# Last chunk's old-state product placed after its gates, both bank pairs from block 1, two norms centred by a product, and the block count in three pieces

## What was changed

Four things, all in the second layer:

- The last chunk's product of the old state (`gruw[:, 1, 2P:3P]` with `zT`) follows directly on its gates, into the side bank. VectorE's `mid` of that chunk runs between the first two turned blocks and ScalarE's `new` before the first block, where before the product stood in block 0 and `mid` ended, with `new`, behind block 0's work. The last chunk's norm, logits, counts and table rows move up by about one block.
- `ALONE` is 1 instead of 3, so that blocks use both pairs of banks in turn from block 1.
- The norms of chunks 0 and 1 in front of the second experts are centred by a product with the centring matrix `cmat` in a bank of their own; the product of the mean and VectorE's subtraction fall away. The turned rows of these two chunks also get their own bank, and ScalarE copies them before the router's exponent. Several tasks stand at other steps.
- `route_starts`, thirteen small operations of VectorE on one partition, is cut into three parts at three steps, the last one with the block list behind the last step of the loop.

```diff
--- before.py
+++ after.py
@@ -139,40 +139,43 @@
 MAIN_PE = {
     (0, 0): [("spread", 3)], (0, 1): [("spread", 4)], (0, 2): [("spread", 5)], (0, 3): [("turned", 1)], (0, 4): [("spread", 6), ("gates", 0, 1)],
     (0, 5): [("spread", 7)], (0, 6): [("spread", 8)], (0, 7): [("turned", 2)], (0, 9): [("mid", 0, 1)], (1, 7): [("gates", 0, 2)],
-    (1, 10): [("mid", 0, 2)], (2, 1): [("turned", 3)], (2, 9): [("turned", 4)], (2, 10): [("turned", 5), ("gates", 1, 0)], (3, 3): [("mid", 1, 0)],
-    (3, 10): [("turned", 6)], (4, 0): [("turned", 7)], (4, 4): [("turned", 8), ("mean", 3, 0)], (4, 7): [("var", 3, 0)], (4, 10): [("logits", 3)],
-    (5, 1): [("ztok", 0)], (5, 3): [("prefix", 0)], (6, 0): [("gates", 1, 1)], (6, 2): [("mid", 1, 1)], (6, 8): [("mean", 3, 1)],
-    (7, 0): [("var", 3, 1)], (7, 4): [("logits", 4)], (7, 5): [("ztok", 1)], (7, 7): [("prefix", 1)]}
+    (1, 10): [("mid", 0, 2)], (2, 3): [("turned", 3)], (2, 9): [("turned", 4)], (2, 10): [("turned", 5), ("gates", 1, 0)], (3, 3): [("mid", 1, 0)],
+    (3, 10): [("turned", 6)], (4, 0): [("turned", 7)], (4, 4): [("turned", 8)], (4, 5): [("mean", 3, 0)], (4, 7): [("var", 3, 0)], (5, 0): [("logits", 3), ("ztok", 0)],
+    (5, 4): [("prefix", 0)], (6, 0): [("gates", 1, 1)], (6, 2): [("mid", 1, 1)], (6, 9): [("mean", 3, 1)],
+    (7, 0): [("var", 3, 1)], (7, 5): [("logits", 4), ("ztok", 1)], (7, 9): [("prefix", 1)]}
 MAIN_DVE = {
-    (0, 0): [("blend", 0, 0)], (0, 4): [("add", 0, 0)], (1, 0): [("mid", 0, 1)], (1, 4): [("blend", 0, 1)], (1, 6): [("add", 0, 1)],
+    (0, 2): [("blend", 0, 0)], (0, 5): [("add", 0, 0)], (1, 0): [("mid", 0, 1)], (1, 4): [("blend", 0, 1)], (1, 6): [("add", 0, 1)],
     (1, 7): [("top", 1)], (2, 0): [("share", 1)], (2, 1): [("rest", 1, 0)], (2, 2): [("rest", 1, 1)], (2, 4): [("mid", 0, 2)],
     (2, 6): [("blend", 0, 2)], (2, 7): [("add", 0, 2)], (2, 10): [("top", 2)], (3, 3): [("share", 2)], (3, 4): [("rest", 2, 0)],
-    (3, 8): [("mid", 1, 0)], (3, 10): [("rest", 2, 1)], (4, 1): [("blend", 1, 0)], (4, 4): [("add", 1, 0)], (4, 8): [("center", 3, 0)],
-    (5, 0): [("scale", 3, 0)], (5, 3): [("scores", 3), ("ranks", 3), ("picks", 3)], (5, 5): [("weights", 3)], (5, 7): [("slots", 3)], 
-    (6, 5): [("mid", 1, 1)], (6, 7): [("blend", 1, 1)], (6, 9): [("add", 1, 1)], (7, 1): [("center", 3, 1)], (7, 5): [("scale", 3, 1)],
-    (7, 8): [("scores", 4), ("ranks", 4), ("picks", 4)], (7, 10): [("weights", 4)], (8, 1): [("slots", 4)], (8, 3): [("starts", 0)], (8, 6): [("list", 0)]}
+    (3, 8): [("mid", 1, 0)], (3, 10): [("rest", 2, 1)], (4, 1): [("blend", 1, 0)], (4, 4): [("add", 1, 0)],
+    (4, 10): [("scale", 3, 0)], (5, 2): [("scores", 3), ("ranks", 3), ("picks", 3)], (5, 4): [("weights", 3)], (5, 6): [("slots", 3)], 
+    (6, 5): [("mid", 1, 1)], (6, 7): [("blend", 1, 1)], (6, 9): [("add", 1, 1)], (7, 4): [("scale", 3, 1)],
+    (7, 7): [("scores", 4), ("ranks", 4), ("picks", 4)], (7, 9): [("weights", 4)], (8, 0): [("slots", 4)], (8, 4): [("starts", 0)], (8, 6): [("starts", 1)],
+    (8, 10): [("starts", 2), ("list", 0)]}
 MAIN_ACT = [
     ("spread", 3), ("spread", 4), ("spread", 5), ("turned", 1), ("spread", 6), ("spread", 7), ("gates", 0, 1), ("spread", 8), ("new", 0, 1),
     ("turned", 2), ("gates", 0, 2), ("factor", 1), ("part", 1, 0), ("part", 1, 1), ("part", 1, 2), ("turned", 3), ("new", 0, 2), ("turned", 4),
     ("factor", 2), ("support", 0), ("gates", 1, 0), ("part", 2, 0), ("turned", 5), ("part", 2, 1), ("new", 1, 0), ("part", 2, 2), ("table",),
-    ("turned", 6), ("turned", 7), ("turned", 8), ("center", 3, 0), ("var", 3, 0), ("rank", 3), ("ztok", 0), ("support", 1), ("table", "tanh"),
-    ("gates", 1, 1), ("new", 1, 1), ("table",), ("center", 3, 1), ("var", 3, 1), ("rank", 4), ("ztok", 1)]
-PRE_ACT = [("support", 2), ("gates", 1, 2)]
-PRE_DVE = [("mid_r", 1, 2)]
-PE1A = {0: [("mid", 1, 2)], 6: [("logits", 5)]}
-PE1B = {2: [("mean", 3, 2)], 3: [("var", 3, 2)], 7: [("prefix", 2)], 8: [("ztok", 2)], 10: [("xtok", 0)], 11: [("xtok", 1)], 12: [("xtok", 2)]}
-ACT1A = {0: [("new", 1, 2)], 4: [("table",)], 7: [("table", "tanh")]}
-ACT1B = {2: [("center", 3, 2)], 4: [("var", 3, 2), ("table", "silu")], 7: [("rank", 5), ("table", "silu")], 8: [("ztok", 2)],
-         10: [("xtok", 0)], 11: [("xtok", 1)], 12: [("xtok", 2)]}
-DVE1A = {0: [("mid_n", 1, 2)], 1: [("blend", 1, 2), ("add", 1, 2)]}
-DVE1B = {2: [("center", 3, 2)], 4: [("scale", 3, 2)], 6: [("scores", 5), ("ranks", 5), ("picks", 5)], 7: [("weights", 5)], 8: [("slots", 5)],
-         9: [("order",)], 10: [("list", 1)]}
-ALONE = 3
+    ("turned", 6), ("turned", 7), ("turned", 8), ("center", 3, 0), ("var", 3, 0), ("ztok", 0), ("rank", 3), ("support", 1), ("table", "tanh"),
+    ("gates", 1, 1), ("new", 1, 1), ("table",), ("center", 3, 1), ("var", 3, 1), ("ztok", 1), ("rank", 4)]
+PRE_ACT = [("support", 2), ("gates", 1, 2), ("new", 1, 2)]
+PE1A = {2: [("mean", 3, 2)], 3: [("var", 3, 2)], 5: [("logits", 5)]}
+PE1B = {6: [("prefix", 2)], 7: [("ztok", 2)], 9: [("xtok", 0)], 10: [("xtok", 1)], 11: [("xtok", 2)]}
+ACT1A = {3: [("table",)], 6: [("table", "tanh")]}
+ACT1B = {2: [("center", 3, 2)], 3: [("var", 3, 2), ("table", "silu")], 6: [("rank", 5), ("table", "silu")], 7: [("ztok", 2)],
+         9: [("xtok", 0)], 10: [("xtok", 1)], 11: [("xtok", 2)]}
+DVE1A = {0: [("blend", 1, 2), ("add", 1, 2)]}
+DVE1B = {2: [("center", 3, 2)], 3: [("scale", 3, 2)], 4: [("spans",)], 5: [("scores", 5), ("ranks", 5), ("picks", 5)], 6: [("weights", 5)], 7: [("slots", 5)],
+         8: [("order",)], 9: [("list", 1)]}
+ALONE = 1
 CONSTS1 = 15
 KEEP = LATE - E
-DVE1B.setdefault(5, []).append(("spans",))
 DVE_PLACE = {b - 1: b for b in range(NB - KEEP, NB)}
 SENDS = {5: [(t, j) for t in tiles(C - 1) for j in range(2)]}
+
+
+def centred(l, c):
+    return l == 3 and c < C - 1
 
 
 def pair(b):
@@ -340,12 +343,21 @@
         B_ACC = bk[5]
         B_F = [bk[4], bk[7], bk[6]]
         B_MROW, B_RDEN = bk[7], bk[4]
+        B_XC, B_TOK = bk[2], bk[1]
         GRU_BANK = [[[bk[1], bk[2], bk[3], bk[1]]] * C] * 2
         B_H1, B_H3 = [bk[6], bk[1]], [bk[7], bk[2]]
         B_X, B_HT, B_Y = bk[4], bk[5], bk[3]
 
         def ln_bank(l, c):
             return B_SIDE
+
+        def ln_means(n):
+
+            return sum(not centred(*key) for key in LN_ORDER[:n + 1])
+
+        def token_bank(name, c):
+
+            return B_TOK if (name, c) in (("htok", 0), ("htok", 1)) else B_SIDE
 
         def ln_buffers(l, c):
 
@@ -628,6 +640,8 @@
             def ln_square(l, c):
                 n = LN_AT[l, c]
                 xc, y, _ = ln_buffers(l, c)
+                if centred(l, c):
+                    xc = B_XC[:, 0:width(c)]
                 at(act, "ln_xc", n + 1)
                 at(act, "ln_z", n - 1)
                 nc.scalar.activation(y, xc, ACT.Square).then_inc(s["ln_sq"], 1)
@@ -866,7 +880,7 @@
 
                 at(act, f"{name}_ps", n + 1)
                 k = len(tiles(c))
-                read = B_SIDE[:, 0:k * P].rearrange("p (t d) -> p t d", t=k)
+                read = token_bank(name, n % C)[:, 0:k * P].rearrange("p (t d) -> p t d", t=k)
                 if name == "xtok":
                     nc.scalar.copy(x3tok[:, c * 4:c * 4 + k, :], read).then_inc(s["xtok_set"], 1)
                 else:
@@ -987,6 +1001,9 @@
             def ln_mean(l, c):
                 n, w = LN_AT[l, c], width(c)
                 at(pe, ["", "x1_ready", "x2_ready", "x3_ready"][l], c + 1)
+                if centred(l, c):
+                    nc.tensor.matmul(B_XC[:, 0:w], cmat[:, :], xT[:, cols(c)], start=True, stop=True).then_inc(s["ln_xc"], 1)
+                    return
                 take_side("ln_xc", n + 1)
                 nc.tensor.matmul(ln_bank(l, c)[:, 0:w], meanw[:, 0:1].to_broadcast([P, P]), xT[:, cols(c)],
                                  start=True, stop=True).then_inc(s["ln_mean"], 1)
@@ -1236,6 +1253,7 @@
                     at(pe, "es_set", c + 1)
                     at(pe, "x_edge", C)
                     at(pe, "x3_ready", c)
+                    at(pe, "htok_set", C + c)
                 hz = zT[:, cols(c)]
                 for b, i in ((b_r, 0), (b_z, 1)):
                     nc.tensor.matmul(b[:, 0:w], gruw[:, 0, i * P:(i + 1) * P], src, start=True, stop=False)
@@ -1248,12 +1266,15 @@
                 b_r, b_z, b_ni, _ = GRU_BANK[1][C - 1]
                 at(pe, "gru_in", 112 + 32)
                 at(pe, "x3_ready", C - 1)
+                at(pe, "htok_set", C + C - 1)
                 for b, i in ((b_r, 0), (b_z, 1)):
                     nc.tensor.matmul(b[:, 0:w], gruw[:, 1, i * P:(i + 1) * P], hz, start=True, stop=False)
                 at(pe, "es_set", C)
                 for b, i in ((b_r, 0), (b_z, 1)):
                     nc.tensor.matmul(b[:, 0:w], gruw[:, 0, i * P:(i + 1) * P], es, start=False, stop=True)
                 nc.tensor.matmul(b_ni[:, 0:w], gruw[:, 0, 2 * P:3 * P], es, start=True, stop=True).then_inc(s["gru_ps"], 1)
+                take_side("gru_a", 2 * C)
```

(73 more changed lines are left out.)

## What the kernel has to compute

```python
x = x + _L0_gnn_ref(_layernorm(x), adj, ...)        # distance-weighted messages
x = x + _L0_ffn_ref(_layernorm(x)[None], ...)[0]    # 8 experts, relu, top 2
x = x + _L1_gnn_ref(_layernorm(x), adj, adj, ...)
x = x + _L1_ffn_ref(_layernorm(x)[None], ...)[0]

def _gru_cell(x, hstate, Wih, Whh, bih, bhh):
    ir, iz, inn = jnp.split(x @ Wih.T + bih, 3, axis=1)
    hr, hz, hn = jnp.split(hstate @ Whh.T + bhh, 3, axis=1)
    r = jax.nn.sigmoid(ir + hr)
    z = jax.nn.sigmoid(iz + hz)
    n = jnp.tanh(inn + r * hn)
    return (1.0 - z) * n + z * hstate

# _L1_gnn_ref: three attention heads over the signed graph, then the node cell
    edge_output = _gru_cell(node_support, h, edge_Wih, edge_Whh, edge_bih, edge_bhh)
    edge_support = (sum of three heads _gat_head(h, ...)) / HEADS
    node_output = _gru_cell(edge_support, h, node_Wih, node_Whh, node_bih, node_bhh)
    return de[:, None] * edge_output + dn[:, None] * node_output

# _L1_ffn_ref: 8 experts, SwiGLU of hidden size 341
    probs = jax.nn.softmax(flat @ router_w.T, axis=-1)
    topk_probs, topk_idx = jax.lax.top_k(probs, 2)
    h1 = jnp.einsum('nc,ehc->neh', flat, w1)
    h3 = jnp.einsum('nc,ehc->neh', flat, w3)
    y = jnp.einsum('neh,ech->nec', jax.nn.silu(h1) * h3, w2)
    out = jnp.einsum('ne,nec->nc', gates, y)
```

## Baseline

| what | value |
|---|---|
| time, median of 3 | 514.84 us (513.85 to 515.46) |
| the profiled execution's own time | 515.35 us |
| its span in the profile | 513.5 us |
| TensorE busy | 439.7 us (86%) |
| VectorE busy | 337.6 us (66%) |
| ScalarE busy | 233.6 us (45%) |
| GpSimd busy | 63.6 us (12%) |
| chain that ended last | PE 47%, DVE 26%, ACT 10%, issue 10% |

### One profiled run, no edit

The page is one execution under the profiler, slowest core; times in us unless marked ns, Lnnn a source line. Parts: engine busy times, 40 slices in busy tenths (PEclk is TensorE's granted clock), DMA queues, the critical chain, the costliest instruction groups (busy, mean ns, idle before and its releaser), DMA issues.

```text
span 513.5 us, 6127 instructions
## 1 busy us (share of the span) xinstructions
PE 439.7 (86%) x1754; PEld 255.0 (50%) x1756; DVE 337.6 (66%) x731; ACT 233.6 (45%) x377; POOL 63.6 (12%) x112
## 2 busy tenths in 40 slices
PE   4578597978799998998979998999987878889996
PEld 2533353544455664454644343444434446666886
DVE  0997979787637684224574789596766726774573
ACT  4988779586777651204034222222222114743431
POOL 5000000000010000000000000100320321264433
PEclk9579788998979999989999999999999989999999
DMA  8989300000000100000000000170100012013132
GB/s 287 301 253 400 138 0 0 0 1 1 0 3 0 54 2 0 1 0 2 0 2 0 1 0 31 50 235 26 37 22 1 22 47 57 28 34 89 59 107 80
DMA packets 25355, 30.44 MB, mean 59 GB/s; under 512 B 3266, under 2 KB 19855, under 8 KB 25319
## 3 DMA queue, kind: packets, MB, share of 16 engines
q1 hardware_dynamic: 22711, 26.56, 16.0%
q0 software_dynamic: 1568, 2.92, 1.7%
q10 hardware_dynamic: 1040, 0.52, 0.4%
HBM read 19.73 MB, written 10.26 MB: 58 GB/s over the span
## 4 chain that ended last, share of the span: by engine, by line
PE 47%; DVE 26%; ACT 10%; issue 10%; POOL 3%; DMA 2%; SPq 0%; DVEq 0%; POOLq 0%; ACTq 0%
PE bank L1344 8%; PE bank L1162 5%; DVE pr_ring L2120 3%; PE bank L1123 3%; PE bank L1421 3%; PE bank L1405 3%; PE bank L1292 2%; PE bank L1406 2%; DVE y_units L1546 2%; POOL xg L586 2%; DVE y_units L1557 2%; PE bank L1012 2%; PE bank L1333 2%; DVE t_units L1552 2%; DVE hr_ring L1921 2%
## 5 line engine op out<-in xcount | busy, mean ns | idle before, releaser
L1344 PE MATMUL bank<-pr_ring,hW 128*128 128x512 f32 (+3 forms) x198 | 94.5, 562 | 8.2 <-DVE pr_ring L2120 7.3
L2120 DVE SCALAR_TENSOR_TENSOR pr_ring<-adjT,regR,bank 128x512 f32<-128x512 f32 (+3 forms) x99 | 64.3, 680 | 34.4 <-PE bank L1333 33.2
L1344 PEld LDWEIGHTS bank<-pr_ring,hW 128*128 128x128 f32 (+1 forms) x198 | 34.3, 193 | 39.7 <-DVE pr_ring L2120 23.2
L1012 PE MATMUL bank<-y_units,msg 128*128 128x512 f32 (+3 forms) x66 | 34.4, 653 | 14.5 <-DVE y_units L1567 14.5
L1123 PE MATMUL bank<-hr_ring,W2s 128*128 128x512 f32 (+1 forms) x96 | 46.3, 571 | 0.0
L1921 DVE TENSOR_TENSOR hr_ring<-hr_ring,bank 128x512 f32<-128x512 f32 (+1 forms) x48 | 29.5, 621 | 22.5 <-ACT hr_ring L808 16.0
L808 ACT ACTIVATE hr_ring<-bank,b1c 128x512 f32<-128x512 f32 (+1 forms) x48 | 29.7, 628 | 15.5 <-PE bank L985 15.5
L983 PE MATMUL bank<-zhi,W1hi 128*128 128x512 f32 (+1 forms) x48 | 35.8, 747 | 0.3 <-DVE zlo L1541 0.3
L586 POOL DMA_INDIRECT xg<-rowx,slot x22 | 22.1, 1005 | 72.2 <-DVE slot L1678 62.6
L2161 DVE TENSOR_TENSOR hbuf<-hbuf,bank 128x341 f32<-128x341 f32 x30 | 15.3, 508 | 19.9 <-PE bank L1406 17.6
L1012 PEld LDWEIGHTS bank<-y_units,msg 128*128 128x128 f32 (+1 forms) x66 | 14.0, 224 | 27.8 <-DVE y_units L1567 18.3
(11 more groups left out here) (350 smaller groups left out, 871.2 us busy)
## 6 DMA issues: line engine op xcount, KB each, us to landing
xg<-zeros SPq DMA_DIRECT2D x1, 6110.0 KB
wall<-in_w SPq DMA_DIRECT2D x2, 1364.0 KB
adjT<-in_adjT SPq DMA_DIRECT2D x1, 2560.0 KB
xblk<-xg SPq DMA_DIRECT2D x30, 65.0 KB, 1.8
adjT<-in_adjT SPq DMA_DIRECT2D x1, 1650.0 KB
adjT<-in_adjT SPq DMA_DIRECT2D x3, 512.0 KB, 5.7
adjT<-in_adjT SPq DMA_DIRECT2D x1, 1024.0 KB
W1f<-in_W SPq DMA_DIRECT2D x1, 1024.0 KB, 11.6
```

What stands on the lines that cost most here:

```text
L1012: mm = nc.tensor.matmul(B_GNN[:, 0:w], msg[0:r, j, :], y_units[0:r, g % RINGY, i, 0:w], start=(j == 0), stop=(j == T - 1))
L1344: nc.tensor.matmul(B_ACC[:, 0:w], hW[0:r, j, k * P:(k + 1) * P], ring[0:r, 0:w], start=(k == 0 and j == 0), stop=(k == K - 1 and j == T - ...
L2120: nc.vector.scalar_tensor_tensor(out=pr_ring[0:r, 4 + p % R_RING, 0:w], in0=adjT[0:r, j, cols(c)], scalar=g_col[0:r, j, k:k + 1], in1=B_F[ ...
```

## Timing with the edit

Faster: a run takes 1.6% less time than it did.

The changed kernel takes 506.57 us in the median (505.56 to 507.32) against 514.35 us for the kernel before in the same comparison. The ratio is 0.9836, 95% interval 0.9802 to 0.9869: 8.4 us less. The profiled execution has a span of 503.8 us; TensorE is busy for 434.5 us of it, VectorE for 336.8, ScalarE for 233.5.

A forecast was written before the change was run, and what follows sets the result against it. Bound by chunk 1's slots up to block 0, then by TensorE and VectorE alternating until the second group; 4 + 2 + 1 = 7 us, discounted a little for new waits, gave 508.5 us, range 505.0 to 511.8.

The forecast's parts named there:

- block 0 hangs on chunk 1's slots and not on TensorE: Up to block 0: chunk 1's slots release scatters and their landing, then block 0's products; TensorE is not what it waits for.
- the 2.02 us wait behind the counts: TensorE's wait behind the counts: said to vanish, but only from TensorE's slack.
- The size of this term: Path up to block 0: 4 us, 3 from chunk 1's path and about 1 from chunk 0's norm.
- the second chunk's path: Chunk 1's norm, logits and turned rows: 3 us of the 3.8 us that TensorE idles there.
- the first chunk's norm: Chunk 0's norm in the loop: about 1 us more gained.
- three remedies: Chunk 1's path: product centring drops a VectorE pass, turned rows skip the side-bank wait, slots come one step earlier; 3 us.
- Blocks 0 to 3: First blocks: 2 us, as old-state product and tanh leave the chain and banks alternate; VectorE's blend still stands between.
- The wait for the second group: Second group's load: rows written one block earlier, so TensorE no longer waits for it; 1 us, the rest only slack.
- counter-case: Blocks 0 to 2: crowded work idles TensorE, its low clock eats all three gains, 516.5 us; slower given 0.03.
- The two chains: Chunk 1's slots up to block 0; from there TensorE and VectorE alternating until the second group, then blocks every 2.26 us.
- the three terms: Gains of 4 us up to block 0, 2 us in blocks 0 to 3 and 1 us at the second group.

The follow-up runs named there:

- the loop's part alone: Kernel before plus only chunks 0 and 1 centred by a product, turned rows' own bank, new steps and count in three pieces: 510.04 us, ratio 0.9898.
- the blocks' part alone: Kernel before plus only the last chunk's earlier old-state product and later work, and both pairs of banks from block 1: 509.23 us, ratio 0.9864.

## Review

### Why the time fell by 8.4 us, and what the prediction had right

The main cause of the measured gain is the path to the second chunk's slots, which release the scatters, the loads and so block 0. From the loop's first factor to block 0 the kernel before takes 156.48 us and the changed one 151.06: 5.42 of 8.54 us. Of the other 3.12 us, 1.49 come between block 0 and block 3, 1.45 between block 3 and block 14, and 0.18 behind it. The halves were built alone: the loop's part alone is 4.92 us shorter by its trace (ratio 0.9898), the blocks' part alone 3.55 us (0.9864), and they add up to the whole.

- **That block 0 hangs on chunk 1's slots and not on TensorE** was right. From the first scatter to block 0 it is 16.0 to 16.2 us in nine of ten kernels, the one with added products in between excepted, whatever the loop did. TensorE's last products of the loop start 6.6 us sooner after the first factor, at 141.39 instead of 148.00 us, and with it the 2.02 us wait behind the counts has gone, but it only waits longer for the load: 2.72 us at the first turned block against 1.86. Cutting the count in three shows no gain beyond that slack, as forecast; it was not tried by itself.
- **The size of this term** was forecast as 4 us, 3 from the second chunk's path and 1 from the first chunk's norm, and is 5.3 at the slots (140.31 to 135.00 us). By the start of the factor product ahead of the second chunk's norm, 1.38 us are gained; 0.86 of these come before any of these norms, so that the first chunk's norm and routing gave 0.52 us and not 1 (after a loss of 1.28 there, of which below), and the second chunk's path 3.93 us and not 3. The forecast took its 3 us from TensorE's waits at the second chunk's norm, and named three remedies: the centring by a product, the turned rows' own bank, and slots one step earlier. For the centring that step was wrong. With the centring undone and the scale a step later, the slots came 133.43 us after the first factor, sooner than the changed kernel's 135.00; with the centring kept and only the scale a step later, after 133.03. So the centring is worth 0.40 us, and the change's own early step of the scale costs 1.97 us: in both chunks three passes of VectorE stand in front of a numerator that TensorE waits for, 0.98 us in the first (1.28 us of the loss) and 1.23 us in the second (0.69 us of it).
- **What does carry it.** (1) 1.62 us are TensorE's clock. In the kernel before, two waits of 1.27 and 1.07 us at the second chunk's logits and turned rows were followed by the half clock from 396.8 to 400.2 us. Nine small products in these waits, with nothing of the change, kept it at 1.00 and brought the slots from 140.31 to 138.69 us. By the Trainium skill, "TensorE: Matmul & The Clock Gate", section "What's actually happening", the engine runs at 1.2 or at 2.4 GHz. The trace agrees: four turned tiles took 1.09 us in the low stretch and 0.63 us outside it. (2) 0.86 us come from the first chunk's blend, which the changed list puts two steps later. In the kernel before, TensorE waits 1.27 us for a numerator behind the blend's three passes (the row below this list). Some twenty steps into the loop the traces with the new lists are at 37.25 to 37.27 us after the first factor, those with the old ones at 38.12 or 38.13, and this blend and its sum are the only entries that differ up to there; it was not moved by itself. The forecast did not see this one at all. (3) What is left of 5.3 us, with the scale's loss of 1.97 and the centring's 0.40 counted, is some 4.4 us. It belongs to the other steps, among them chunk 1's slots one step sooner, and to the turned rows' own bank, and was not taken apart; the parts can also overlap, as the clock follows the waits. The bank has a measurement only against the changed kernel: with the turned rows put back into the side bank, the slots came 1.39 us later, all of it at the first chunk, where a wait of 0.60 us and a half clock of 3.4 us came. The kernel before had neither there (it waited 0.18 us at the full clock), and at the second chunk the same 0.60 us, at the full clock, cost nothing.
- **Blocks 0 to 3** were forecast to give 2 us and gave 1.49 (10.05 to 8.56 us). With only the blocks' half of the change, at the same clock as in the kernel before, they gave 1.81 us, so the size was nearly right; in the changed kernel's trace the half clock lasted 6.8 us and not 3.4. Both pairs of banks from block 1 carry most of it: with blocks 0 to 2 on one pair, the changed kernel took 10.83 us for them, though with the half clock for 10.2 us, and at the full clock one pair and both pairs took 8.55 and 6.96 us, 1.59 apart (the first is the old kernel, so the last chunk's cell differs too). With TensorE kept busy ahead of block 0, the low clock of the changed kernel proved to cost 2.08 us up to block 14. The forecast had this clock only as its counter-case, which would eat all gains; that did not come.
- **The wait for the second group** was forecast at 1 us. TensorE waited 1.14 us for that load in the kernel before, and does not wait for it in the changed one, so this was right. From block 13 to block 14 it now takes 2.26 us instead of 4.00, but 0.49 us of these 1.74 are the last chunk's turned rows, which only stand one block earlier now; blocks 3 to 13 take 0.29 us longer (31.38 to 31.67), and 1.45 us are left from block 3 to block 14.

The wait behind the first chunk's blend in the kernel before:

```profile
268.65 1.12 PE L1344 MATMUL bank<-pr_ring,hW 128*128 128x512 f32 x2 [1.27 <-DVE pr_ring L2120]
```

The time of 506.57 us lies in the forecast range of 505.0 to 511.8 us and 1.9 us under the forecast 508.5. The two chains and the signs of the three terms were right. But for a part of the largest term the reason was wrong, and two effects it lacked, the clock ahead of the slots and the place of one blend, made good for the centring that brings almost nothing and for the early scale that costs 1.97 us; to that extent the near size is luck.

### What to carry to other kernels

When an engine works through its list in order, the step at which a side task stands can be worth more than the task: moving the scale of two norms by one step was worth 2 us, taking a whole pass out of both norms 0.4. Price a short wait of TensorE by the products that follow it too; look at the granted clock behind the wait, and try a few idle products in it before rebuilding the work. Count two traces from a common instruction ahead of the change, since 1.4 us of this pair's difference lay in code that was the same.

### What the hardware showed that was not expected

The clock fell after waits that are each shorter than 1.3 us with 1.8 us of products between them (at 394 and 397 us in the kernel before), and, at chunk 0 with the turned rows in the side bank, in a wait of 0.60 us that followed one of 0.98 us with 2.1 us of products between them. It did not fall after the changed kernel's waits of 0.98 us at chunk 0 and of 1.23, 0.74 and 0.61 us at chunk 1, nor after the 0.60 us at chunk 1 with the side bank. So the length of a wait alone did not decide it here. What does was not settled.

The low clock at block 0 is not the same in each execution either: its first pair of up products took 1.50 us in the changed kernel and 0.96 us in the one with the later scale, although both waited as long for the rows (2.72 and 2.73 us). In the first the half clock began 1.1 us ahead of these products, in the second 0.6 us behind their start. By the Trainium skill, "TensorE: Matmul & The Clock Gate", section "What's actually happening", the number of products that run slowly after a start differs from run to run of one kernel. The traces here agree so far as like kernels can show it.
